# A gated state-space and expert block: the opening reordered, an element's finish put ahead of the next one's preparation, and one mask moved to VectorE

**Profiler page.** One profiled execution on the slowest core, in us unless ns is written; L12 is line 12 of the kernel. 1 busy time (PEld: TensorE's weight loads), 2 busy tenths in 40 slices (PEclk: granted clock), 3 DMA queues, 4 the chain that ended last, 5 costly groups with the idle time before them and its releaser, 6 DMA issues.

```text
span 208.3 us, 2992 instructions
## 1 busy us (share of the span) xinstructions
PE 174.5 (84%) x990; PEld 101.8 (49%) x990; DVE 170.6 (82%) x286; ACT 125.1 (60%) x278; POOL 120.5 (58%) x95
## 2 busy tenths in 40 slices
PE   8579996089837689877899998599999999899993
PEld 6148861025211124432566555155655666578782
DVE  0798599977999999969998996959988996687524
ACT  2559669977935462875568486536558663335452
POOL 0043429185962957985199999997969683200000
PEclk9999998558856655995999999889999999999999
DMA  6900244931250121040010303100000000002100
GB/s 196 337 2 3 61 115 119 356 109 51 71 133 0 50 57 47 17 134 0 3 53 0 102 0 101 53 0 0 0 3 0 2 0 5 0 25 68 58 28 25
DMA packets 17215, 12.43 MB, mean 60 GB/s; under 512 B 1736, under 2 KB 16560, under 8 KB 17072
## 3 DMA queue, kind: packets, MB, share of 16 engines
q1 hardware_dynamic: 15872, 11.14, 17.8%
q10 hardware_dynamic: 1328, 1.10, 1.8%
HBM read 8.03 MB, written 4.19 MB: 59 GB/s over the span
## 4 chain that ended last, share of the span: by engine, by line
PE 48%; DVE 21%; issue 12%; ACT 9%; POOL 7%; POOLq 1%; DVEq 0%; ACTq 0%
PE work L1057 17%; DVE state L799 7%; PE y_ps L1016 5%; DVE du_ps L790 5%; POOL state L547 4%; PE work L958 4%; PE delta_ps L942 4%; DVE conv L753 4%; PE du_ps L974 3%; PE delta_ps L974 3%; PE work L1055 3%; ACT da L592 2%; ACT gate_z L605 2%; PE du_ps L977 2%; PE delta_ps L977 2%
## 5 line engine op out<-in xcount | busy, mean ns | idle before, releaser
L547 POOL TENSOR_TENSOR state<-state,c_rep 128x1024 f32<-128x1024 f32 x31 | 73.1, 2361 | 26.6 <-DVE state L799 26.5
L799 DVE TENSOR_TENSOR_SCAN state<-da,du_ps 128x512 f32<-128x512 f32 x64 | 77.3, 1209 | 0.8 <-ACT da L592 0.8
L592 ACT ACTIVATE da<-delta_ps,a_neg 128x256 f32<-128x256 f32 x128 | 53.3, 473 | 24.4 <-PE delta_ps L974 20.8
L1057 PE MATMUL work<-ew,xnt 128*128 128x256 f32 x256 | 65.0, 383 | 0.0
L687 ACT ACTIVATE relus<-work,mask 128x256 f32<-128x256 f32 x64 | 30.4, 474 | 39.5 <-PE work L1057 38.0
L790 DVE TENSOR_TENSOR du_ps<-du_ps,b_rep 128x512 f32<-128x512 f32 x64 | 43.6, 682 | 10.1 <-PE du_ps L974 7.6
L1057 PEld LDWEIGHTS work<-ew,xnt 128*128 128x128 f32 x256 | 44.6, 194 | 8.6
L974 PE MATMUL du_ps<-stack,spread 96*128 96x512 bf16 x60 | 25.9, 432 | 19.5 <-DVE state L799 16.1
L974 PE MATMUL delta_ps<-stack,spread 96*128 96x512 bf16 x60 | 26.4, 440 | 1.3 <-ACT da L592 1.3
L1016 PE MATMUL y_ps<-state,gather 128*32 128x256 f32 x256 | 23.6, 451 | 0.0
L974 PEld LDWEIGHTS du_ps<-stack,spread 96*128 96x128 bf16 x60 | 6.2, 103 | 35.0 <-DVE state L799 17.4
(11 more groups left out here) (98 smaller groups left out, 194.4 us busy)
## 6 DMA issues: line engine op xcount, KB each, us to landing
turn<-parts SPq DMA_DIRECT2D x9, 256.0 KB, 2.6
stack<-turn SPq DMA_DIRECT2D x18, 128.0 KB, 2.9
ew<-ew_in SPq DMA_DIRECT2D x1, 2048.0 KB, 8.1
xs<-x_in ACTq DMA_DIRECT2D x1, 1024.0 KB, 8.2
out<-x SPq DMA_DIRECT2D x8, 128.0 KB, 1.8
turn<-parts SPq DMA_DIRECT2D x6, 128.0 KB, 1.9
stack<-turn SPq DMA_DIRECT2D x12, 64.0 KB, 2.0
ctx<-ctxt SPq DMA_DIRECT2D x2, 256.0 KB, 4.6
```

The costliest lines, as they stand in the source:

```text
L547: nc.gpsimd.tensor_tensor(strips, strips, c_wide, ALU.mult).then_inc(scaled, 1)
L592: ins = nc.scalar.activation(da[:, m % DA_RING, cols], delta_ps[:, m % 2, cols], ACT.Exp, scale=a_neg[:, at:at + 1])
L799: nc.vector.tensor_tensor_scan(state[:, m // NU % RING, cols], da[:, m % DA_RING, :], du_ps[:, m % DU_RING, :], 0.0, ALU.mult, ALU.add).th ...
L1057: ins = nc.tensor.matmul(ps, xnt[:, b, t, k, :], ew[:, k, cols], start=False, stop=(k == 1))
```

**Timings so far.**

| | before |
|---|---|
| timed median (lowest to highest of 3) | 214.52 us (211.51 to 214.87) |
| the profiled execution's own time | 210.14 us |
| its span | 208.3 us |
| PE (TensorE matmul) busy | 174.5 us, 84% |
| DVE (VectorE) busy | 170.6 us, 82% |
| ACT (ScalarE) busy | 125.1 us, 60% |
| POOL (GpSimd) busy | 120.5 us, 58% |
| granted TensorE clock, 32 to 40 us | 0.68 of full speed |
| granted TensorE clock, 40 to 76 us | 0.64 of full speed |
| granted TensorE clock, 160 us to the end | 1.00 of full speed |

**Reference program.**

```python
def _ssm_forward(hidden_states, z, in_proj_w, conv_w, conv_b, x_proj_w, dt_proj_w, dt_proj_b, A_log, D):
    x = jnp.einsum('ed,bld->bel', in_proj_w, hidden_states)
    xp = jnp.pad(x, ((0, 0), (0, 0), (DC - 1, 0)))
    xc = jax.lax.conv_general_dilated(xp, conv_w[:, None, :], window_strides=(1,), padding='VALID', dimension_numbers=('NCH', 'OIH', 'NCH'), feature_group_count=DI)
    u = jax.nn.silu(xc + conv_b[None, :, None])
    x_dbl = jnp.einsum('ke,bel->bkl', x_proj_w, u)
    dt_lo = x_dbl[:, :DR]
    Bm = x_dbl[:, DR:DR + DS]
    Cm = x_dbl[:, DR + DS:]
    delta = jax.nn.softplus(jnp.einsum('er,brl->bel', dt_proj_w, dt_lo) + dt_proj_b[None, :, None])
    A = -jnp.exp(A_log)
    def step(state, xs):
        d_t, B_t, C_t, u_t = xs
        dA = jnp.exp(d_t[..., None] * A)
        state = state * dA + (d_t * u_t)[..., None] * B_t[:, None, :]
        y_t = jnp.einsum('ben,bn->be', state, C_t)
        return (state, y_t)
    ...
    y = y + D[None, :, None] * u
    y = y * jax.nn.silu(z)
    return jnp.swapaxes(y, 1, 2)

def _L0_ffn_ref(x, gate_w, gate_b, expert_w, expert_b):
    gate_logits = jnp.einsum('nsd,de->nse', x, gate_w) + gate_b
    _, top_idx = jax.lax.top_k(gate_logits, K)
    all_out = jax.nn.relu(jnp.einsum('nsd,edo->nseo', x, expert_w) + expert_b)
    sel = jnp.take_along_axis(all_out, top_idx[..., None], axis=2)
    return sel.mean(axis=2)

x = x + jnp.tanh(g_xattn[0]) * _L0_xattn_ref(ctx_1024, _layernorm(x, axis=-1), ...)
x = x + jnp.tanh(g_ffn[0]) * _L0_ffn_ref(_layernorm(x, axis=-1), ...)
```

**Change tried.** The opening: ScalarE's copy of `dt_lo` for element 0 goes to VectorE, between the second and the third step of the second convolution. u of elements 2 and 3 moves from the opening into `gates_of_z`, behind that function's table load. The statistics of x are cut into pieces of 3, 2 and 3 tiles, and the pieces are put behind the first step sizes, behind the first bank's multiplication, and behind the second step sizes. GpSimd's part of them goes behind the first split of the step sizes. The matmuls of ones become 30 + 30 + 42 + 16 in place of 30 + 50 + 30, they write to a bank of `du_ps`, and the wait for the convolution moves to the first `spread_unit`.

The table: in a bank that holds both, the finishing tasks come before the preparing ones. Element 1 has its own list, with `xt`, `logits` and `choose` one bank later, and the units' banks are rounded differently. The masks of element 1 are made by VectorE, as those of elements 2 and 3 were.

```diff
-BUSY_BETWEEN = 50
-BUSY_THEN = 30
+BUSY_INPUT = 30
+BUSY_BETWEEN = 42
+BUSY_THEN = 16
...
+FINISH_1 = (("gate", 4), ("yt", 5), ("residual", 6), ("normalize", 8), ("xt", 10), ("logits", 11), ("choose", 12))
...
-    return NU * SB * (b + 1) + UNITS_FROM + unit * UNITS_IN // UNITS
+    return NU * SB * (b + 1) + UNITS_FROM + (unit * UNITS_IN + UNITS // 2) // UNITS
...
+    for b in range(NB - 1):
+        for name, bank in (FINISH, FINISH_1, FINISH_2)[b]:
+            at[banks * (b + 1) + bank].append((name, b))
     for b in range(1, NB):
         for name, bank in PREPARE_1 if b == 1 else PREPARE:
             at[(0 if b == 1 else banks * b) + bank].append((name, b))
...
-        for name, bank in FINISH_2 if b == NB - 2 else FINISH:
-            at[banks * (b + 1) + bank].append((name, b))
...
 GpSimd:
-            pool.wait_ge(z_vars, 1)
-            nc.gpsimd.tensor_tensor(rstd[:], var_eps[:], v("power"), ALU.pow).then_inc(z_rstd, 1)
-            pool.wait_ge(z_rstd, 1)
-            nc.gpsimd.tensor_tensor(neg_mean_rstd[:], neg_mean[:], rstd[:], ALU.mult).then_inc(z_bias, 1)
...
             def choose_mask(b):
-                if b >= NB - 2:
+                if b:
                     return
...
             for n in range(len(halves_of(0))):
                 rest(0, n)
                 low(0, n)
+            pool.wait_ge(z_vars, 1)
+            nc.gpsimd.tensor_tensor(rstd[:], var_eps[:], v("power"), ALU.pow).then_inc(z_rstd, 1)
+            pool.wait_ge(z_rstd, 1)
+            nc.gpsimd.tensor_tensor(neg_mean_rstd[:], neg_mean[:], rstd[:], ALU.mult).then_inc(z_bias, 1)
...
 ScalarE:
                 nc.scalar.preload_act_table_set("silu_and_others")
+                activate_u(2)
+                activate_u(3)
                 act.wait_ge(z_bias, 1)
...
             activate_u(0)
             activate_u(1)
-            run["dt_lo"](0)
-            activate_u(2)
-            activate_u(3)
             nc.scalar.preload_act_table_set("natural_log_exp_and_others")
...
 VectorE:
+            def copy_dt_lo():
+                ps = await_slot(dve, "dt_lo", 0)
+                nc.vector.tensor_copy(dt_lo[:, 0, :], ps[0:DR, :]).then_inc(free_of("dt_lo", 0), 1)
...
                 for lag in range(1, DC):
+                    if lag == DC - 1 and between is not None:
+                        between()
...
-                if b < NB - 2:
+                if b == 0:
                     last.then_inc(top_found, 1)
                     return
...
+            def z_stats(first, end):
+                for t in range(first, end):
+                    last = nc.vector.bn_stats(stats[:, t, :], xs[:, t // H, t % H, :])
+                return last
+            def z_moments():
+                link(z_stats(5, NB * H))
+                for t in range(NB * H):
+                    last = nc.vector.bn_aggr(moments[:, t, :], stats[:, t, :])
+                link(last)
+                nc.vector.tensor_scalar(neg_mean[:], moments[:, :, 0], -1.0, None, ALU.mult)
+                nc.vector.tensor_scalar(var_eps[:], moments[:, :, 1], EPS, None, ALU.add).then_inc(z_vars, 1)
             convolve(0)
-            convolve(1)
+            convolve(1, copy_dt_lo)
             dve.wait_ge(ld_x, 16)
-            (the same statistics, all 8 tiles at once)
             delta_of(0, 0)
+            z_stats(0, 3)
             dve.wait_ge(a_exped, 1)
...
             make_dbu(0)
+            z_stats(3, 5)
...
                     if NU * i + n == 0:
                         delta_of(0, 1)
+                        z_moments()
...
 TensorE:
-                    nc.tensor.matmul(delta_ps[:, 0, 0:P], ones[:], ones[:], start=True, stop=True)
+                    nc.tensor.matmul(du_ps[:, DU_RING - 1, 0:P], ones[:], ones[:], start=True, stop=True)
...
                 if m == 0:
                     pe.wait_ge(ld_direct, 16)
+                    pe.wait_ge(conv_done, H * NB // PAIR)
                     pe.wait_ge(vals_done, 1)
...
             pe.wait_ge(ld_xp, 32)
+            keep_busy(BUSY_INPUT)
             for name, b in FIRST:
                 run[name](b)
-                if name == "dt0":
-                    pe.wait_ge(conv_done, H * NB // PAIR)
+                if name == "dt1":
                     keep_busy(BUSY_BETWEEN)
```

More of the change, by code:

```diff
@@ L738, in link, with convolve @@
                 dve.wait_ge(dve_step, steps[0])
-            def convolve(q):
+            def copy_dt_lo():
+                ps = await_slot(dve, "dt_lo", 0)
+                nc.vector.tensor_copy(dt_lo[:, 0, :], ps[0:DR, :]).then_inc(free_of("dt_lo", 0), 1)
+            def convolve(q, between=None):
                 cols = slice(q * PAIR * L, (q + 1) * PAIR * L)
```

**After the run.** Change in run time: +2.6%.

The changed kernel takes 218.44 us (median of 10 runs, 215.71 to 222.47), beside 212.84 us for the kernel before (10 runs, 211.39 to 214.87). The ratio is 1.026, with a 95% interval of 1.020 to 1.032: it is slower.

What follows compares the result with a forecast made beforehand. The prediction took ScalarE to hold up everything around the gates and TensorE to be nearly always busy from the middle on. Gains of 0.8 us (opening) and 1.4 us (middle) sum to 2.2 us: 214.5 to 212.3 us, range 208.8 to 216.0.

Steps and rivals of the forecast that it cites:

- a matter of finish and preparation: Middle, element 1's choice: finish ahead of preparation, with VectorE masks and a later transposition, should shorten the 3.6 us hole by 1.4 us.
- masks on VectorE should shorten the hole behind element 1's choice (-1.4 us): Middle, TensorE's hole of 3.6 us from about 130.1 to 133.64 us: masks, later transposition and order save 1.4 us, by guess.
- The opening (-0.8 us): Opening: first spreading matmul 1.9 us earlier, at about 19.0 us, less 1.1 us for moved u; about 0.8 us gained.
- The 1.1 us for u of elements 2 and 3: Opening, ScalarE: u, 1.15 us, now directly ahead of the 4.04 us of gates, was counted as +1.1 us.
- The postponed statistics: VectorE, between the first scans: the rest of the statistics was counted as nothing, VectorE being idle again before the gates end.
- What is won is kept: From the middle on: TensorE is nearly always busy, so the gains of 0.8 and 1.4 us last to the end.
- The other side that I named: Opening: VectorE pays 2.0 us of statistics, ScalarE 1.1 us, nothing starts sooner: 217.6 us; slower by over 2% got 0.07.

**Why the prediction was wrong.**

I forecast 212.3 us, a gain of 2.2 us on 214.5 us, with a range of 208.8 to 216.0 us. The changed kernel takes 218.44 us, a loss of 5.6 us on 212.84 us.

**The main cause.** Two parts of the change lose time, and the rest of it, taken together, gains. With the transposes of elements 1 and 2 put back behind the expert units of their bank, and the masks of element 1 put back on GpSimd, the kernel takes 209.21 us, 0.984 (0.974 to 0.993) of the kernel before. The first of the two is the larger: with only the transposes put back the kernel takes 213.59 us, and with only the masks put back 215.67 us.

**The step that was missing: the order within a bank.** I took the new order for a matter of finish and preparation, and counted it only as part of a gain. It also put the transposes ahead of the previous element's expert units. Both PSUM slots are then held until VectorE's residual in the next bank. TensorE stands still for 2.51 us, runs the next unit at half speed, and issues the next spreading matmul, for which VectorE waits, only behind two units. This cost 3.4 us of the scans' lead in the trace. Putting the transposes back removed that jump and 4.85 us of time. The expert units were in the table, and the two slots and the engines' issue in the table's order were known before the run.

**The step that failed: masks on VectorE should shorten the hole behind element 1's choice (-1.4 us).** They lengthened it. I had read the hole as 3.6 us in which VectorE's masks could save time. In the trace of the kernel before, TensorE stood still there twice, for 1.21 and 1.19 us, and each time a scan of VectorE ended the pause, while VectorE was busy without a break from 130 to 136 us. VectorE was what TensorE waited for, and I gave it more to do. TensorE's pause is 3.68 us in the changed kernel (133.21 to 136.89 us), 5.39 us with the transposes put back, and 1.90 us with the masks on GpSimd as well. I priced no instruction for the masks. Undisturbed they take 0.6 us (0.17, 0.26 and 0.17 us). Here they took 1.7 us in the changed kernel and 3.4 us in the one with the transposes put back, since they ran into GpSimd instructions of 0.7 to 2.3 us and ended only behind them. In time the masks cost 2.8 us (218.44 against 215.67), or 4.4 us when the transposes do not stall (213.59 against 209.21).

**The opening (-0.8 us).** The first spreading matmul came 1.15 us earlier, where I had estimated 1.9 us. The 1.1 us for u of elements 2 and 3 were right: ScalarE's table load began 0.56 us earlier and the gates 0.50 us later (37.46 against 36.96 us). But I had the gates begin 0.8 us earlier. The postponed statistics were not free at first, as I had counted them: the second scan was 0.84 us late after the first had been 1.15 us early. VectorE made up for them only behind the gates, where it waited 0.51 and 1.06 us in place of 0.79 and 1.76 us, and by scan 10 it was 0.57 us ahead. On the kernel before, the new opening alone had a ratio of 0.998 (0.994 to 1.002): a loss of more than 0.2% is excluded, and a gain is not shown.

**"What is won is kept", since TensorE is nearly always busy behind the middle.** This holds for losses as well. After scan 45 the lag never shrank for good: 3.24 us there, 5.11 us at scan 61, and 7.3 us at the end of the span. The last part contains two expert units at half clock, at 189.8 to 193.4 us in the changed kernel (granted clock 0.83 from 190 to 200 us, 1.00 in the kernel before). This is not the two losses' doing: the trace of the new opening alone has such a stretch too (granted clock 0.57 from 186 to 190 us).

**The other side that I named**, 217.6 us through the statistics and u, is near the measured time, but it is not what happened: the new opening alone shows no loss.

**What stays open.** The new order alone, put into the kernel before, lost 3.6 us of its scans' time at the same place and yet took 213.57 us beside 213.54 us. Its trace shows what offset that: the order gained 1.50 us earlier, as element 0 was finished, and behind element 1's choice TensorE did the same matmuls in 3.49 us in place of 5.06 us, at a granted clock of 1.00 in place of 0.74 and 0.83. With the new opening and the masks on VectorE added, in the same banks, this stretch took 5.88 us and the kernel 217.10 us. Why the clock was granted in full in the one kernel and not in the others was not tested. Nor was the share of the later banks and the other rounding measured by itself, with the transposes and the masks put back.

**What to carry to other kernels.**

When in-order engines share a task table and a small ring of buffers, ask of each moved task who frees its buffer and behind what; a task whose buffer comes free in a later bank belongs behind those whose buffers come free at once. Price a small instruction moved to VectorE by what GpSimd will be doing at that moment, not by its own size. And read a change of order against every list that shares the bank, not only against the one that it is named after.

**What was not expected of the hardware.**

A cast of 128x4 elements on VectorE took 0.17 us with GpSimd at rest, and 0.40, 0.70 and 1.42 us when it began inside a GpSimd `tensor_tensor`; each time it ended 0.02 to 0.03 us after that instruction. Not every small instruction waits: the search for the best experts just ahead of the cast (FIND_INDEX8, 128x8) took 0.16 us inside the same GpSimd instruction, at 132.95 us in the changed kernel. TensorE's granted clock fell after some short pauses: behind the idle time of 2.51 us the next unit's four matmuls took 1.92 us in place of 1.03 us, and behind the pause of 3.68 us the granted clock was 0.50 from 136 to 140 us. A stall upstream was so paid a second time, at 1.2 GHz in place of 2.4 GHz. It is not always so: behind pauses of 0.70 and 1.19 us the clock stayed at 1.00 with the new order alone, while the kernel before, behind pauses of 1.21 and 1.19 us, had 0.74 and 0.83.
